# All 16 heads of one sequence per slot in place of 4 heads of four sequences, in a conditioned attention layer

## The diff under test

A slot now takes the four head tiles of one sequence. q and k of a whole group are kept, in two copies: their projections (unchanged in shape, head tile t of a group at a time) run four slots ahead of the slot that is in its softmax, so that eight of them stand ahead of slot 0. v and y are kept for single sequences (two buffers of v, one of y), and the second layer norm follows each slot: statistics and power in slot n + 1, transposes and modulation in slot n + 2, output projection in slot n + 3, all inside the loop. The banks and buffers that only the last group used go. At the start the loads are reordered (q's weights directly behind the first four x), the small vectors are turned in two steps, raw weights lie in other buffers, both embedding halves come earlier, and the low part of the output weights is made in slot 0.

```diff
-        v = [sb(f"v{i}", [P, GB, D]) for i in (0, 1)]
-        y = [sb(f"y{i}", [P, GB, D]) for i in (0, 1)]
+        v = [sb(f"v{i}", [P, D]) for i in (0, 1)]
+        y = sb("y", [P, D])
...
-        q_T = sb("q_T", [P, GT])
-        k_T = sb("k_T", [P, GT])
+        q_T = [sb(f"q_T{i}", [P, KT, GT]) for i in (0, 1)]
+        k_T = [sb(f"k_T{i}", [P, KT, GT]) for i in (0, 1)]
...
             for m in range(GB):
                 load_x(m)
-            load_mask_row(0)
-            sp.dma_start(v_bias[:, :], v_b.partition_broadcast(P)).then_inc(rows_in, 16)
-            sp.dma_start(o_bias[:, :], out_b.partition_broadcast(P)).then_inc(rows_in, 16)
+            load_w("q")
             sp.dma_start(cond_raw, cond[:, :]).then_inc(cond_in, 16)
...
             def scores(s):
-                pe.wait_ge(q_kept, s + 1)
-                pe.wait_ge(k_kept, s + 1)
+                g, at = s // GB, slice((s % GB) * TOK, (s % GB + 1) * TOK)
                 if s > 0:
                     pe.wait_ge(exp_done, HPT * s)
-                for b in range(GB):
-                    cols = slice(b * TOK, (b + 1) * TOK)
+                for t in range(KT):
+                    if s % GB == 0:
+                        pe.wait_ge(q_kept, KT * g + t + 1)
+                        pe.wait_ge(k_kept, KT * g + t + 1)
                     for h in range(HPT):
                         rows = slice(HD * h, HD * (h + 1))
-                        last = mm(score[h][:, cols], q_T[rows, cols], k_T[rows, cols], start=True, stop=True,
+                        last = mm(score[h][:, t * P:(t + 1) * P], q_T[g % 2][rows, t, at], k_T[g % 2][rows, t, at], start=True, stop=True,
                                   tile_position=(HD * h, 0))
...
             pe.wait_ge(ident_done, 2)
-            pe.wait_ge(vec_in, 8 * 16)
-            nc.tensor.transpose(bank_t[:, 0:64], vec_rows[:, :], ident[0:64, 0:64]).then_inc(vec_turned, 1)
+            pe.wait_ge(vec_in, 4 * 16)
+            nc.tensor.transpose(bank_t[:, 0:16], vec_rows[0:16, :], ident[0:16, 0:16]).then_inc(vec_turned, 1)
...
+            for j in range(1, KT):
+                pe.wait_ge(q_kept, j)
+                project("q", j)
+                if j == 1:
+                    bias_parts_of("v", bank_y)
...
+                    turn_z(GB, score[0])
+                    turn_z(GB + 1, score[1])
+                if j == 2:
+                    pe.wait_ge(cond_done, 1)
+                    embed_parts(0)
+                    turn_z(GB + 2, score[2])
+                    turn_z(GB + 3, score[3])
+                if j == 3:
+                    embed_sum(0)
+                pe.wait_ge(k_kept, j)
+                project("k", j)
+            pe.wait_ge(w_split, W_AT["v"] + 1)
+            pe.wait_ge(q_kept, KT)
+            project_v(0, bank_a)
+
+            for s in range(SEQS + 3):
...
                 if within(s):
                     scores(s)
...
                 if within(s - 1):
                     pe.wait_ge(probsT_done, HPT * s - 1)
                     turn_probs(s - 1, 3)
...
+                if within(s + 4):
...
+                    project("q", s + 4)
...
+                    weigh(s - 1)
+                if within(s + 8):
...
+                    turn_z(s + 8, bank_t)
+                if within(s + 4):
+                    if s > 0:
+                        pe.wait_ge(v_added, s + 1)
+                    project("k", s + 4, 0, 7)
                 if within(s - 1):
                     turn_y(s - 1)
...
                     turn_probs(s, 0)
+                if within(s + 4):
+                    project("k", s + 4, 7, 5)
+                if within(s - 3):
+                    if within(s + 4):
+                        pe.wait_ge(q_kept, s + 5)
+                    elif s - 3 <= SEQS - 3 or s - 3 == SEQS - 1:
+                        pe.wait_ge(out_added, s - 3)
+                    project_out(s - 3, out_bank(s - 3), 0, 3)
                 if within(s):
                     pe.wait_ge(probsT_done, HPT * s + 1)
                     turn_probs(s, 1)
+                if within(s - 2):
...
+                    turn_z2(s - 2, bank_y)
+                if within(s - 3):
+                    project_out(s - 3, out_bank(s - 3), 3, 9)
                 if within(s):
                     pe.wait_ge(probsT_done, HPT * s + 2)
                     turn_probs(s, 2)
...
+                if within(s + 1):
...
+                    project_v(s + 1, bank_b)
...
             def stats_y(s):
-                g, t = s // KT, s % KT
                 ve.wait_ge(y_done, s + 1)
-                for b in range(GB):
-                    V.bn_stats(stats2[g % 2][:, b, t, :], y[g % 2][:, b, t * P:(t + 1) * P]).then_inc(stat2_done, 1)
-
-            def moments_y(g):
-                ve.wait_ge(stat2_done, GB * KT * (g + 1))
+                V.bn_stats(stats2[:, :], y[:, :]).then_inc(stat2_done, 1)
+                ve.wait_ge(stat2_done, s + 1)
                 carry_wait(2 * GB)
-                for b in range(GB):
-                    V.bn_aggr(mv2[:, b, :], stats2[g % 2][:, b, :, :]).then_inc(aggr2_done, 1)
-                ve.wait_ge(aggr2_done, GB * (g + 1))
-                V.tensor_scalar(var2[:, :], mv2[:, :, 1], EPS, None, ALU.add).then_inc(var2_done, GB)
+                V.bn_aggr(mv2[:, :], stats2[:, :]).then_inc(aggr2_done, 1)
+                ve.wait_ge(aggr2_done, s + 1)
+                V.tensor_scalar(var2[:, :], mv2[:, 1:2], EPS, None, ALU.add).then_inc(var2_done, 1)
```

More of the change, by code:

```diff
@@ L105, in cond_attention @@
         yT = sb("yT", [P, GT])
-        rsum = sb("rsum", [P, HPT * GB])
+        rsum = sb("rsum", [P, HPT * KT])
         held = sb("held", [P, 3 * GB])
         late = sb("late", [P, ET, D])
[L110 to L114, removed]
-        res = sb("res", [P, GB, D])
[L117 to L120, removed]
+        z2 = [late[:, i, :] for i in (0, 1)]
+        u_half = [late[:, 2 + i, :] for i in (0, 1)]
+        act = [late[:, 4 + i, :] for i in (0, 1)]
+        hT_hi = [sb(f"hT_hi{i}", [P, KT, P], F32R) for i in (0, 1)]
+        hT_lo = [sb(f"hT_lo{i}", [P, KT, P], F32R) for i in (0, 1)]
+        res = sb("res", [P, GB, D])
+        raw = {"q": [probs[k][:, :] for k in range(KT)], "k": [probsT[k][:, :] for k in range(KT)],
+               "v": [k_T[1][:, k, :] for k in range(KT)], "o": [res[:, k, :] for k in range(KT)]}
+        cond_raw = late[0:SEQS, ET - 2:ET, :].rearrange("p a n -> p (a n)")
+        bias_parts = q_T[1][:, 0:3, :]
+        vec_rows = yT[:, 0:P]
         cond_half = yT[:, P:P + ET * SEQS].rearrange("p (k s) -> p k s", s=SEQS)
@@ L214, in _ @@
             load_x(2 * GB)
+            load_w("o")
+            sp.wait_ge(emb_summed, 1)
+            load_emb(1)
+            load_mask_row(1)
+            sp.dma_start(o_bias[:, :], out_b.partition_broadcast(P)).then_inc(rows_in, 16)
+            for m in range(2 * GB + 1, 3 * GB):
+                load_x(m)
             for s in range(SEQS + 3):
[L217 to L220, removed]
+                if s == 1:
                     sp.wait_ge(w_split, 4)
@@ L223, in _ @@
                         load_res(n)
[L224 to L233, removed]
+                if within(s + 12):
+                    load_x(s + 12)
+                if s % GB == 1 and 2 <= s // GB + 1 < G:
+                    load_mask_row(s // GB + 1)
+                if GB <= s < SEQS:
+                    load_res(s)
+                if s - 3 >= 0:
+                    store(s - 3)
             for b in range(GB):
@@ L278, in project_out, with turn_tiles @@
                     last.then_inc(out_done, 1)
-            def turn_tiles(bank, src, b):
+            def turn_tiles(bank, src):
                 for k in range(KT):
-                    last = nc.tensor.transpose(bank[:, k * P:(k + 1) * P], src[:, b, k * P:(k + 1) * P], ident[:, :])
+                    last = nc.tensor.transpose(bank[:, k * P:(k + 1) * P], src[:, k * P:(k + 1) * P], ident[:, :])
                 return last
@@ L308, in turn_probs @@
                 pe.wait_ge(exp_done, HPT * s + h + 1)
-                for b in range(GB):
-                    cols = slice(b * P, (b + 1) * P)
-                    last = nc.tensor.transpose(bank_t[:, cols], probs[h][:, cols], ident[:, :])
-                last.then_inc(probs_turned, 1)
+                turn_tiles(bank_t, probs[h]).then_inc(probs_turned, 1)
             def weigh(s):
-                g, t = s // KT, s % KT
-                if t == 0:
-                    pe.wait_ge(v_masked, GB * (g + 1))
+                pe.wait_ge(v_masked, s + 1)
                 pe.wait_ge(probsT_done, HPT * (s + 1))
-                for b in range(GB):
-                    cols = slice(b * P, (b + 1) * P)
+                for t in range(KT):
+                    cols = slice(t * P, (t + 1) * P)
                     for h in range(HPT):
-                        last = mm(bank_y[HD * h:HD * (h + 1), cols], v[g % 2][:, b, t * P + HD * h:t * P + HD * (h + 1)],
```

(248 more changed lines are left out.)

262 lines of the change are left out of this document (100 added, 162 removed).

## The computation

```python
# x: (32, 128, 512), emb: (32, 1024), src_mask: (32, 128); H = 16 heads of 32; all float32
xn = layer_norm(x, norm_w, norm_b)
q = (xn @ q_w + q_b).reshape(Bx, Tx, H, -1)
k = (xn @ k_w + k_b).reshape(Bx, Tx, H, -1)
att = jnp.einsum('bnhl,bmhl->bnmh', q, k)
att = att + (1.0 - mask) * -1000000.0
att = jax.nn.softmax(att, axis=2)
v = ((xn @ v_w + v_b) * src_mask[:, :, None]).reshape(Bx, Tx, H, -1)
y = jnp.einsum('bnmh,bmhl->bnhl', att, v).reshape(Bx, Tx, Dx)
e = jax.nn.silu(emb) @ emb_w + emb_b
scale, shift = jnp.split(e[:, None, :], 2, axis=2)
h = layer_norm(y, sb_norm_w, sb_norm_b) * (1.0 + scale) + shift
return x + jax.nn.silu(h) @ out_w + out_b
```

## The kernel as it stood

| what | value |
|---|---|
| median of 3 runs | 598.06 us (596.65 to 598.11) |
| the profiled execution, its own time | 596.57 us |
| its span | 594.8 us |
| TensorE matmul busy | 557.2 us (94%), 4579 matmuls |
| VectorE busy | 473.8 us (80%) |
| ScalarE busy | 347.3 us (58%) |
| GpSimd busy | 153.4 us (26%) |
| chain that ended last, share of TensorE | 92% |

### One profiled run, no edit

One profiled execution on the slowest core, in us unless ns is written; L12 is line 12 of the kernel. 1 busy time (PEld: TensorE's weight loads), 2 busy tenths in 40 slices (PEclk: granted clock), 3 DMA queues, 4 the chain that ended last, 5 costly groups with the idle time before them and its releaser, 6 DMA issues.

```text
span 594.8 us, 12221 instructions
## 1 busy us (share of the span) xinstructions
PE 557.2 (94%) x4579; PEld 440.6 (74%) x4579; DVE 473.8 (80%) x1048; ACT 347.3 (58%) x1301; POOL 153.4 (26%) x147
## 2 busy tenths in 40 slices
PE   2998989899999999999999999999999999997647
PEld 2676766678878778878887788878878778785546
DVE  5676788788888888888888888888888877888645
ACT  2716575666656656567655656567665655777212
POOL 1031100113233332223223332213323322211225
PEclk9999999999999999999999999999999999999889
DMA  7740421010111111121112111121111111111112
GB/s 241 269 155 19 151 77 41 19 36 19 54 55 53 40 52 55 54 72 36 54 56 59 42 43 55 54 72 37 37 36 54 37 38 35 37 37 35 37 54 88
DMA packets 19867, 37.13 MB, mean 62 GB/s; under 512 B 2049, under 2 KB 2113, under 8 KB 19809
## 3 DMA queue, kind: packets, MB, share of 16 engines
q1 hardware_dynamic: 19696, 36.31, 18.3%
q10 hardware_dynamic: 112, 0.03, 0.0%
HBM read 27.95 MB, written 8.39 MB: 61 GB/s over the span
## 4 chain that ended last, share of the span: by engine, by line
PE 92%; DVE 3%; ACT 2%; DMA 1%; issue 1%; POOL 0%; ACTq 0%
PE bank_b L245 31%; PE bank_a L245 29%; PE bank_t L311 10%; PE score L303 6%; PE bank_y L322 5%; PE bank_t L282 3%; PE bank_y L329 2%; PE bank_y L282 2%; DMA yT<-in_mask_BxS_ff_dram 1%; ACT probs L506 1%; PE bank_a L382 1%; PE bank_t L245 0%; DVE neg_max L702 0%; ACT k_T L493 0%; PE bank_y L245 0%
## 5 line engine op out<-in xcount | busy, mean ns | idle before, releaser
L506 ACT ACTIVATE probs<-score,neg_max 128x128 f32<-128x128 f32 x512 | 180.0, 377 | 8.5 <-DVE neg_max L702 8.5
L506 ACT ACTIVATION_READ_ACCUMULATOR probs<-score,neg_max 128x1 f32 x512 | 111.6, 218 | 0.0
L702 DVE TENSOR_REDUCE neg_max<-score 128x4 f32<-128x512 f32 x128 | 88.5, 692 | 4.4
L600 POOL TENSOR_TENSOR rstd<-var,minus_half 128x1 f32<-128x1 f32 (+1 forms) x37 | 24.7, 667 | 260.2 <-DVE var L675 207.1
L699 DVE TENSOR_TENSOR score<-score,mask_row 128x512 f32<-128x512 f32 x128 | 88.5, 691 | 2.0 <-PE score L303 2.0
L311 PE MATMUL bank_t<-ident,probs 128*128 128x128 f32 x512 | 79.1, 277 | 8.7 <-ACT probs L506 6.6
L311 PEld LDWEIGHTS bank_t<-ident,probs 128*128 128x128 f32 x512 | 60.1, 140 | 28.4 <-DVE probsT L707 10.4
L605 POOL TENSOR_TENSOR v<-v,mask_tab 128x512 f32<-128x512 f32 x32 | 42.1, 1315 | 124.5 <-DVE v L691 124.5
L707 DVE COPY probsT<-bank_t 128x512 f32<-128x512 f32 x64 | 44.2, 690 | 28.7 <-PE bank_t L311 28.7
L524 ACT ACTIVATE hT_hi<-late 128x512 fp32r<-128x512 f32 x30 | 19.0, 632 | 76.2 <-DVE late L746 76.2
L512 ACT ACTIVATE probsT<-bank_t 128x512 f32<-128x512 f32 x64 | 37.9, 593 | 35.6 <-PE bank_t L311 35.6
(11 more groups left out here) (151 smaller groups left out, 1152.0 us busy)
## 6 DMA issues: line engine op xcount, KB each, us to landing
z<-in_x_dram SPq DMA_DIRECT2D x32, 256.0 KB, 2.7
res<-in_x_dram SPq DMA_DIRECT2D x32, 256.0 KB, 2.9
out_dram<-res SPq DMA_DIRECT2D x32, 256.0 KB, 2.0
late<-in_L_cond_emb_w_dram SPq DMA_DIRECT2D x2, 2048.0 KB, 8.0
mask_row<-in_mask_BxS_ff_dram SPq DMA_DIRECT2D x8, 256.0 KB, 3.7
y<-in_L_cond_q_w_dram SPq DMA_DIRECT2D x4, 256.0 KB, 7.7
v<-in_L_cond_k_w_dram SPq DMA_DIRECT2D x4, 256.0 KB, 7.0
late<-in_L_cond_v_w_dram SPq DMA_DIRECT2D x4, 256.0 KB, 7.3
```

The costliest lines, as they stand in the source:

```text
L506: last = act_fn(probs[h][:, cols], score[h][:, cols], ACT.Exp, bias=neg_max[:, s % 2, c:c + 1], accum_out=exp_sum[:, s % 2, c:c + 1])
L702: V.tensor_reduce(neg_max[:, s % 2, h * GB:(h + 1) * GB], score[h][:, :].rearrange("p (b n) -> p b n", b=GB), axis=AX_X, op=ALU.max, negat ...
```

## Measured

Slower: a run takes 2.6% more time than it did.

The changed kernel takes 612.57 us (median of 4 runs, 611.4 to 614.59) against 597.36 us for the kernel before on the same chip: ratio 1.0256, 95% interval 1.0234 to 1.0278. The span of its profiled execution is 609.6 us against 594.8 us, so 14.8 us are to be explained.

What follows compares the result with a forecast made beforehand. TensorE was taken to set the pace. Slot 28 near 513 us, plus 49 us of bare slots and 25 us for the last sequence, gave a span of 587 to 590 us; predicted time 592.5 us, range 586 to 600.

Steps and rivals of the forecast that it cites:

- The middle does not move: Steady slots: TensorE stays full with matmuls unchanged in number and shape, one slot per 16.7 us.
- The only way to a slower end that was named: Each slot's wait chain 0.2 to 0.3 us longer, 28 times, giving about 601 us; slower had chance 0.15.
- A bare slot, one without q and k, takes 12.3 us: Slots 28 to 31: the softmax chain sets some 12.3 us per slot, 49 us together, TensorE partly idle.
- The last sequence takes 25 us: End: about 6 us to y and its norm, then two partly overlapping 9.5 us passes, modulation to output projection.
- The first scores at 49.5 us, 3 us of them won by earlier loads: Head: slot 0 scores at 52.4 us with nine projections needed, less about 3 us from earlier loads.
- From slot 0 to slot 28, 463 us: 28 slots of 16.7 us, less missing output projections and turns, plus 3.5 us embedding and 4 us waits.
- The term for waits: Slot 0 to slot 28: 4 us of waits added in the sum.
- the clock of 0.84: Kernel before, last weighting to the end: 38.7 us, said to be at a clock of 0.84.

## Afterwards

### Why the prediction was wrong

The forecast was 592.5 us, from 586 to 600, and a gain; measured was a loss of 2.56%, 612.57 us.

**The main cause: the change takes covering work away from the last four slots.** Before, q and k were projected one slot ahead, so slots 28 to 30 still had them and TensorE was busy throughout: 13.5 us each (500.39 to 540.75 us). After, all q and k are done by slot 27. Slots 28 to 30 have 11.0 us of matmuls left in a fixed order, with most of the output projection and all of the v projection behind a wait for VectorE, and take 14.63 us each. Then the last sequence goes through norm, modulation, SiLU and output behind the one before it. With the 18.2 us of moved work set off, everything from slot 28 on lost 10.0 of the 14.8 us. With the v projection alone moved forward in slots 28 to 30 the kernel took 604.98 us; with the last sequence alone taken ahead of its predecessor's output, 605.5 us; with both and 24 idle transposes that kept the clock up at the start, 597.4 us, level with the kernel before (ratio 1.0004, 0.9987 to 1.0021). The other 4.8 us were lost ahead of slot 28, nearly all before slot 0, and half of them to TensorE's clock.

The middle came out as forecast; four other terms of the sum came out too small. The two large ones, of nearly the same size, are the head and the bare slots:

- *The middle does not move* (16.7 us a slot, TensorE full). Right: 16.68 us a slot (324.84 to 341.52 us), 843 matmuls in 100 us against 841. The only way to a slower end that was named, 0.2 to 0.3 us more in every slot, did not happen; the loss came from elsewhere.
- *A bare slot, one without q and k, takes 12.3 us.* This step failed, and it is the one behind the main cause. It was taken from slot 31 of the old kernel, where 13.5 us lie between its first mask add and the weighting of its result; how 13.5 became 12.3 was not worked out. That slot has no v projection at the end. In the new slots 28 to 30 the v projection follows the last wait, and VectorE begins the next slot by waiting for it. The term was 14.63 us for three slots and 12.6 for slot 31, 56.5 us in place of 49. The chain that ended last shows the loop, 8.2 us of VectorE and 6.5 us of TensorE in turn; with the v projection out of it the slots took 11.8, 12.4 and 12.4 us.
- *The last sequence takes 25 us*, 6 us to its norm and twice a pass of 9.5 us from modulation through the output projection. It took 29.7, from 579.88 us to the end: 7.4 us to the modulation of sequence 30 (587.29), 7.8 to that of 31 (595.09), 11.3 from there to the end of its output projection, and 3.2 for adding and storing the output, which the sum had no term for. The passes do overlap, by 3.5 us, but each takes 11.3 us. The normalised y of sequence 31 was there at 590.9 us; its turn came at 594.3, inside the output projection of 30, and the multiplication for its SiLU, whose factor was ready at 597.1, came at 599.2 on VectorE, behind adding the output of 30. With the order turned the span fell by 5.8 us, some 1.4 us of it because the last projection then ran at the full clock.
- *The first scores at 49.5 us, 3 us of them won by earlier loads.* They came at 57.3 us. The first transpose did start at 5.5 us and not 9.7, but the first q projection at 19.07 and not 19.40: it waited 2.0 us for VectorE's split of q's weights, so the loads were not what bound it, and the 3 us were not won. The trace shows where the earlier start went, though no run was made on it. ScalarE's table load of 1.28 us now starts at 9.66 us, behind the first transposes and ahead of the copies that wait for them, where the old kernel had it at 3.68 us in idle time; and ScalarE rounds q's weights (11.93 us, 2.55 us) between the two pairs of copies, for which VectorE waits 2.1 us. The projection then ran at a granted clock of 0.50, and took 5.3 us in place of 2.8, which the sum had no term for. With idle transposes in the gaps alone it took 3.0 us, though the kernel came only to 611.74 us, as 0.9 us went to a lower clock at the end. Besides, TensorE is idle for 12.7 us before slot 0 against 10.8 in the old kernel, 1.5 us of it in two waits for ScalarE's copy of bias parts, behind the first and the second q projection. So of the 4.8 us that the head lost, 2.5 are the clock and 1.9 are idle time.
- *From slot 0 to slot 28, 463 us.* 466.1 (57.34 to 523.42), a miss of 3 us. The term for waits was too small: 4 us, where TensorE was idle for 7.9 us.

The lines of ScalarE's table load, changed kernel, then the kernel before:

```profile
9.66 1.28 ACT L489 ACT_TABLE_LOAD   x1 [9.66 <-PE score L277]
```

```profile
3.68 1.28 ACT L498 ACT_TABLE_LOAD   x1 [3.68 <-issue]
```

The four misses, 7.8 + 3.1 + 7.5 + 4.7 = 23.1 us, are the distance from the low end of the forecast span, 587 us, to 609.6 us, but for the rounding of the sum. Small slips of the forecast change nothing here: 34.3 + 14 + 4 is 52.3 and not 52.4; 587 to 590 us is 5 to 8 us below 594.8; with the 1.8 us between span and time it gives 589 to 592 and not 592.5; and the clock of 0.84 is that of 560 to 570 us, over the 38.7 us it was 0.87.

On the clock, the Trainium skill, "TensorE: Matmul & The Clock Gate", section "What's actually happening", says that the clock is throttled by default and that activity releases it. On activity this case agrees: TensorE had waited from 5.7 to 8.5 us, for 1.0 us before 16.1 and from 17.1 to 19.1 us before the projection that ran at half the clock, and with transposes in the gaps it ran at the full one. The throttled default is not what its rows show: the granted clock is 1.00 from 0 to 5 us in both kernels, before the first matmul.

The Trainium skill, "Perfetto Trace Analysis", section "Optimization Strategy", advises looking for gaps on the chosen engine within the timestamps of one regime, as the most contended engine changes over time. The trace agrees: over the whole span TensorE was 92% busy, in a slot of 14.63 us it was busy for 11.0 us and VectorE for 11.9.

### What to carry to other kernels

A software pipeline that runs further ahead does not remove work, it moves it from the last slots to before the first; price the slots that lose it by the program's order on each engine, as a loop of waits, and not by the sum or the longest busy time. Work for which a following engine waits at once, such as the v projection here, belongs ahead of the slot's last wait wherever nothing covers it. A queue in program order makes the last item wait for its predecessor's slow step, so the drain wants an order of its own.

### What the runs showed of the hardware that was not expected

- Both levels of the clock can be read from one instruction: matmuls of 512 columns followed each other by 0.43 us at a granted clock of 0.50 (1.2 GHz), and by 0.23 us at 1.00 (2.4 GHz). The Trainium skill, "TensorE: Matmul & The Clock Gate", section "Wait — 56ns, not 53.3ns?", has 426.7 and 215.7 ns for this size; the first agrees, and for the second the measurement of these three-product projections, 8% more, decides.
- An earlier start of TensorE was no gain here: in the changed kernel it began at 5.5 us and not at 9.7 us, but with gaps between its pieces. Its last piece ended at 17.1 us, the granted clock was 1.00 up to 17.5 us and 0.50 from 18.0 us on, and the projection that came at 19.1 us got half the clock. The kernel before, which began later and had no gap from 11.2 us on, had the full one. With transposes in the gaps the clock stayed at 1.00; that the early start as such costs anything is not shown.
- In the drain with the last sequence taken ahead, VectorE's multiplication for the SiLU took 1.53 us where the same instruction takes 0.68 to 0.70 elsewhere; GpSimd was adding two tiles of the same size during it (593.09 to 594.38 us). With all three edits it took 1.51 us, again beside that addition. No run takes the two apart, so the cause is not shown.
